# Graph network: adjacency tiles loaded by converting transfers from GpSimd

### What is the reference?

```python
h = maximum(layernorm(x), 0)                 # x (2048, 256) float32
Af = adj.astype(float32)                     # adj (2048, 2048) int32, 0 or 1
state = h
for _ in range(5):
    s_in  = state @ in_W.T + in_b
    s_out = state @ out_W.T + out_b
    a_in, a_out = Af @ s_in, Af.T @ s_out
    a = concat([a_in, a_out, state])
    r = sigmoid(a @ r_W.T + r_b)
    z = sigmoid(a @ z_W.T + z_b)
    h_hat = tanh(concat([a_in, a_out, r * state]) @ h_W.T + h_b)
    state = (1 - z) * state + z * h_hat
x = x + tanh(state @ o1_W.T + o1_b) @ o2_W.T + o2_b
h = maximum(layernorm(x), 0)
s = Af @ h[:, 0]
x = x + relu(h @ w_self.T + s[:, None] * sum(w_neigh, axis=1)[None, :])
```

### What does the change do?

The adjacency is loaded by transfers issued from GpSimd that convert int32 to float16 on the way and write straight into `A16`, each with a semaphore of its own. Four are issued at the very start, eight more after GpSimd's constants, and the last four when x has been turned and split, ahead of GpSimd's third degree addition. SyncE's queue holds only x, the weights and the biases. TensorE's transposes and GpSimd's additions wait for the transfers themselves. ScalarE still runs its activation with the row sum over each tile, now from `A16` to one of four scratch buffers in `work`; VectorE's use of a tile still waits for that.

```diff
-        a_in = work[:, 0:8 * 1024].bitcast(I32).rearrange("p (b n) -> p b n", b=2)
+        adj_again = work[:, 0:4 * 2048].rearrange("p (b n) -> p b n", b=4)
...
-        adj_loaded = [sem(f"adj_loaded{b}") for b in range(2)]
+        adj_loaded = [sem(f"adj_loaded{it}") for it in range(TILES)]
...
-            for it in range(TILES):
-                if it >= 2:
-                    sp.wait_ge(adj_cast, it - 1)
-                sp.dma_start(a_in[:, it % 2, :], adj[it * P:(it + 1) * P, :]).then_inc(adj_loaded[it % 2], 16)
-                if it == EARLY - 1:
-                    load_gate_weights()
-                if it == 3:
-                    for q, src in enumerate((r_b, z_b, h_b)):
-                        sp.dma_start(gate_b[:, 2 * q:2 * q + 2],
-                                     src.rearrange("(m p) -> p m", p=P)).then_inc(biases_loaded, 16)
-                    sp.dma_start(o1b[:, :], o1_b.rearrange("(m p) -> p m", p=P)).then_inc(biases_loaded, 16)
+            load_gate_weights()
+            for q, src in enumerate((r_b, z_b, h_b)):
+                sp.dma_start(gate_b[:, 2 * q:2 * q + 2],
+                             src.rearrange("(m p) -> p m", p=P)).then_inc(biases_loaded, 16)
+            sp.dma_start(o1b[:, :], o1_b.rearrange("(m p) -> p m", p=P)).then_inc(biases_loaded, 16)
...
         @block.gpsimd
         def _(pool):
+            def load_adj(it):
+                pool.dma_start(A16[:, it, :], adj[it * P:(it + 1) * P, :]).then_inc(adj_loaded[it], 16)
+
+            for it in range(4):
+                load_adj(it)
             nc.gpsimd.memset(ident[:, :], 0.0).then_inc(ident_zeroed, 1)
...
             nc.gpsimd.memset(deg_out[:, :], 0.0).then_inc(deg_added, 1)
+            for it in range(4, TILES - 4):
+                load_adj(it)
             for it in range(TILES):
+                if it == 2:
+                    pool.wait_ge(x_turned, CHUNKS)
+                    pool.wait_ge(node_split, 2 * CHUNKS)
+                    for late_tile in range(TILES - 4, TILES):
+                        load_adj(late_tile)
...
-                pool.wait_ge(adj_cast, it + 1)
+                pool.wait_ge(adj_loaded[it], 16)
                 pool.wait_ge(deg_added, it + 1)
...
             def cast(it):
-                act.wait_ge(adj_loaded[it % 2], 16 * (it // 2 + 1))
-                if it == TILES - 4:
-                    act.wait_ge(x_turned, CHUNKS)
-                    act.wait_ge(node_split, 2 * CHUNKS)
-                nc.scalar.activation(A16[:, it, :], a_in[:, it % 2, :], ACT.Copy,
+                act.wait_ge(adj_loaded[it], 16)
+                if it >= 4:
+                    act.wait_ge(adj_cast, it - 3)
+                nc.scalar.activation(adj_again[:, it % 4, :], A16[:, it, :], ACT.Copy,
                                      accum_out=deg_col[:, it:it + 1]).then_inc(adj_cast, 1)
...
             def turn_adj(it):
-                pe.wait_ge(adj_cast, it + 1)
+                pe.wait_ge(adj_loaded[it], 16)
```

### What does the profiler show before the change?

How to read it: one execution, slowest core, us unless ns; L and a number is a source line. 1 busy time by engine, 2 the same in 40 slices (tenths; PEclk the granted TensorE clock), 3 DMA queues, 4 the chain that set the end, 5 groups by cost and what they waited for, 6 DMA issues and landing times.

```text
span 1180.3 us, 13946 instructions
## 1 busy us (share of the span) xinstructions
PE 1129.3 (96%) x5770; PEld 554.7 (47%) x5770; DVE 569.2 (48%) x899; ACT 307.7 (26%) x446; POOL 72.5 (6%) x44
## 2 busy tenths in 40 slices
PE   2489999999999999999999999999999999999997
PEld 2365444445444444544444454444445444444466
DVE  7999334355333435433333543333454333335586
ACT  4365212122221112222111221211122111112254
POOL 4663000000000000000000000000000000000300
PEclk9799999999999999999999999999999999999998
DMA  8352000000000000000000000000000000000302
GB/s 314 140 192 94 1 1 1 1 1 1 2 1 1 1 1 1 1 1 1 1 1 1 1 1 1 1 1 1 1 1 1 1 1 1 1 1 1 112 2 72
DMA packets 12989, 28.07 MB, mean 24 GB/s; under 512 B 2304, under 2 KB 10112, under 8 KB 10880
## 3 DMA queue, kind: packets, MB, share of 16 engines
q1 hardware_dynamic: 12928, 27.14, 6.5%
HBM read 25.04 MB, written 2.10 MB: 23 GB/s over the span
## 4 chain that ended last, share of the span: by engine, by line
PE 88%; DVE 10%; DMA 1%; issue 0%; ACT 0%; SPq 0%; DVEq 0%
PE psum L929 45%; PE psum L1036 38%; DVE A L615 2%; PE psum L1069 1%; DVE AT L679 1%; PE psum L1105 1%; PE psum L1164 1%; DVE deg_in L663 1%; DVE AT L659 1%; DMA A<-x_dram 1%; DVE state_n L639 1%; DVE A L906 1%; PE psum L1207 0%; DVE rowmax L654 0%; DVE A L618 0%
## 5 line engine op out<-in xcount | busy, mean ns | idle before, releaser
L1036 PE MATMUL psum<-work,W 128*128 128x512 f16 x2160 | 474.2, 379 | 0.0
L1036 PEld LDWEIGHTS psum<-work,W 128*128 128x128 f16 x2160 | 211.3, 98 | 251.9
L929 PE MATMUL psum<-AT,state_n 128*128 128x512 f16 x1280 | 283.9, 379 | 0.6 <-DVE work L748 0.6
L929 PE MATMUL psum<-A,state_n 128*128 128x512 f16 x1280 | 283.0, 379 | 0.1
L748 DVE SCALAR_TENSOR_TENSOR work<-psum,u_scale,work 128x512 f16<-128x512 f32 x80 | 59.8, 751 | 349.1 <-ACT work L431 349.0
L929 PEld LDWEIGHTS psum<-AT,state_n 128*128 128x128 f16 x1280 | 125.1, 98 | 152.0 <-DVE work L748 1.6
L929 PEld LDWEIGHTS psum<-A,state_n 128*128 128x128 f16 x1280 | 125.0, 98 | 148.5 <-DVE state_n L639 0.5
L765 DVE SCALAR_TENSOR_TENSOR psum<-deg_in,c_gate,psum 128x512 f32<-128x512 f16 x120 | 90.4, 753 | 146.3 <-PE psum L1036 146.3
L431 ACT ACTIVATE work<-psum,u_scale 128x512 f16<-128x512 f32 x80 | 54.6, 687 | 389.1 <-PE psum L929 388.7
L446 ACT ACTIVATE psum<-psum,gate_b,inv 128x512 f32<-128x512 f32 x80 | 60.0, 750 | 193.1 <-DVE psum L767 193.1
L767 DVE SCALAR_TENSOR_TENSOR psum<-deg_out,c_gate,psum 128x512 f32<-128x512 f16 x120 | 90.7, 756 | 4.3
(11 more groups left out here) (123 smaller groups left out, 563.8 us busy)
## 6 DMA issues: line engine op xcount, KB each, us to landing
work<-adj_dram SPq DMA_DIRECT2D x16, 1024.0 KB, 4.8
A<-x_dram SPq DMA_DIRECT2D x8, 512.0 KB, 7.9
out_dram<-A SPq DMA_DIRECT2D x8, 256.0 KB, 2.1
AT<-L_gnn_r_W_dram SPq DMA_DIRECT2D x1, 768.0 KB, 13.3
AT<-L_gnn_z_W_dram SPq DMA_DIRECT2D x1, 768.0 KB, 14.2
AT<-L_gnn_h_W_dram SPq DMA_DIRECT2D x1, 768.0 KB, 14.4
A<-L_gnn_o_W_dram SPq DMA_DIRECT2D x2, 256.0 KB, 3.5
AT<-L_gnn_in_W_dram SPq DMA_DIRECT2D x1, 256.0 KB, 13.9
```

What stands on the lines that cost most here:

```text
L929: last = mm(bank[g], state_n[:, part, jt, f * P:(f + 1) * P], adj_moving(g, jt, c), start=(jt == 0 and part == HI), stop=(jt == TILES - 1 ...
L1036: last = mm(bank[b], W16[:, wp, q, k, m * P:(m + 1) * P], src, start=(first and i == 0 and j == 0), stop=(final and i == len(kts) - 1 and ...
```

### What were the times without the change?

| what | value |
|---|---|
| time, median of 3 runs | 1187.77 us (1187.19 to 1188.47) |
| span of the profiled execution | 1180.3 us |
| PE busy | 1129.3 us (96%) |
| DVE busy | 569.2 us (48%) |
| ACT busy | 307.7 us (26%) |
| POOL busy | 72.5 us (6%) |
| chain that ended last | PE 88%, DVE 10%, DMA 1% |
| DMA, read from HBM | 25.04 MB |

### What happened to the run time?

Change in run time: +1.8%.

| | before | after |
|---|---|---|
| time, median | 1187.48 us (1186.20 to 1188.47, 4 runs) | 1207.15 us (1206.93 to 1207.74, 4 runs) |
| ratio to before | | 1.018, 95% interval 1.0154 to 1.0205 |
| span of the profiled execution | 1180.3 us | 1205.1 us |
| u_scale written, end of the first stage | 114.20 us | 139.66 us |
| from there to the end | 1066.1 us | 1065.4 us |

The kernel is about 20 us slower, and all of it lies in the first stage. The runs of the kernel before fall into two groups, near 1181 us and near 1187 us, for a reason that no trace here shows, and its profiled execution (span 1180.3 us) belongs to the lower one, so the two traces differ by 24.8 us and the medians by 19.7 us.

What follows compares the result with a forecast made beforehand. The prediction took VectorE, held up by GpSimd's degree additions, to set the end of the first 115 us. Its terms, -4.3 - 3.6 + 2.5 - 2 + 3 = -4.4 us, led to 1183.5 us, range 1173 to 1199.

Steps and rivals of the forecast that it cites:

- the first 115 us decide and the five steps stay: Whole kernel: the change acts only in the first 115 us; the five steps behind them stay as they are.
- VectorE sets the end of the stage: First stage: VectorE, not the adjacency, sets the end, held up by GpSimd's degree additions; no size of its own.
- The third addition: VectorE's scalings of x: GpSimd's third degree addition leaves them, 4.3 us saved.
- The fourth: Splits of x: GpSimd's fourth degree addition leaves them, 8.49 us less an estimated 4.9 us undisturbed, 3.6 us saved.
- Both are made later: Tiles 1 to 7: the third and fourth additions run beside VectorE's work there, an estimated 2.5 us given back.
- Late in the stage 2 us saved: Late first stage: GpSimd runs ahead, so fewer small diagonal products are held up, 2 us saved.
- x beside four adjacency tiles: Start of kernel: x loads while four adjacency tiles come on another queue, charged 3 us.
- Slow converting transfers, slow issuing and late last tiles: First-stage loads: with x 8 us late and last tiles some 8 us behind, +9 us, 1197 us; any slowdown over 0.2%: 0.31.

### Why was the prediction wrong?

The main cause is double. First, x comes 17.8 us later (the inverse root, which needs all of x, starts at 31.24 us instead of 13.41), because the adjacency transfers on a second queue take most of the DMA engines' time; with them held back until x had landed, the changed kernel took 1187.2 instead of 1207.2 us. Second, GpSimd's degree additions run back to back and hold up VectorE for 19.1 us more in the middle of the stage, from its first copy of a turned tile to its seventh; with additions of two columns instead the changed kernel took 1176.7 us. Savings of 3.9 + 3.9 + 2.8 + 1.0 = 11.6 us stand against these 36.9 us, which gives, but for rounding, the 25.5 us by which the first stage ends later between the traces; the medians differ by 19.7 us. (The terms of the prediction add up to 1183.4 us from 1187.8, not 1183.5; nothing hangs on that.)

Point by point:

- That the first 115 us decide and the five steps stay: right. From the end of the stage the traces have 1066.1 us before and 1065.4 after.
- That VectorE sets the end of the stage and GpSimd's additions hold it up: right up to 113.6 us, and more so than forecast. From there to 136.4 us the chain that ended last runs through TensorE's transposes and products.
- The third addition no longer stands beside VectorE's scalings of x, said to save 4.3 us: right, 3.9 us (12.85 to 8.97). The fourth no longer stands beside the splits of x, 3.6 us: right, 3.9 us (8.49 to 4.62).
- Both are made later, beside VectorE's work, at a price of 2.5 us: this step failed. I counted the two additions that moved, not the rhythm of all fourteen. Before, an addition started when ScalarE had converted a tile, and then GpSimd stood idle until the next tile, so in the middle of the stage VectorE's small diagonal product, 0.24 us long, met no addition. Once all tiles lie ready, the next addition starts as soon as the last one ends or VectorE's product is through. VectorE has two operations in each tile that wait for the end of an addition, that product and the scaling of a unit of weights, so a tile takes two additions of 2048 columns, 8.5 us (copies at 72.81, 81.34 and 89.87 us), where before it took about 5. Five of the six products in the middle took 4.03, 4.04 or 2.35 us, the length of an addition of 2048 or 1152 columns, instead of 0.25. Measured price: 19.1 us, of which the products are 15.6 and the weight scalings 3.5. With the additions started by ScalarE's pass over the tile again, and nothing else changed, the kernel took 1198.9 us, 8.3 less.
- Late in the stage 2 us saved, as the additions are done early: right in direction, 1.0 us. VectorE's products after the seventh copy fell from 7.9 to 1.7 us in all, but then TensorE ended last: from the seventh copy to the end of the stage it is 28.4 us, and 28.4 us with additions of two columns too. A saving that I left out, 2.8 us, came just before the middle, where two products had taken 4.21 us and took 0.41.
- x beside four adjacency tiles, charged with 3 us: the mechanism was right, the size failed: 17.8 us. GpSimd issues not four but twelve tiles by 10.6 us, and the DMA engines share by packets, not by bytes. x comes in packets of 1 KB, and an adjacency row is one packet with 8 KB to read. From 6 to 29 us, while both queues had work, 1119 packets of the adjacency passed and 1124 of x, one for one, and the adjacency had 87.6% of the engines' time against 18.0% (the times of packets overlap a little). With x read in pieces of 4 KB (its rows then stand in another order), and the same tiles beside it, its fourth statistics started at 14.05 us instead of 29.38 and the kernel took 1194.2 us. The Trainium skill, "DMA: Bandwidth & Descriptors", section "Queues, rings and completion order", says that each DMA engine takes turns between its queues packet by packet. The trace agrees, as far as the packets that the profile counts are those.
- Slow converting transfers, slow issuing and late last tiles, named as the way to slower: none of it happened. Twelve issues took GpSimd 2.30 + 4.26 us, a tile took the DMA engines 2.6 us against 2.8 before, and no tile was late behind the transposes. So the case for slower stood on the wrong reasons, except for the late x, and that was put at 8 us where 17.8 came; the additions were not in it.

How GpSimd's additions hold up VectorE is told by the Trainium skill, "SBUF — State Buffer", section "Who interferes with whom": VectorE in its two-port modes, which tensor_scalar can enter, and GpSimd share one pair of ports, and whoever comes first keeps it for the whole instruction while the other waits. The runs agree: the diagonal product, a tensor_scalar, took 4.03 us beside additions of 4.2 us, 2.35 us beside those of 1152 columns, and 0.25 us with additions of two columns.

With x loaded first and the additions started by ScalarE's pass the kernel took 1179.3 us, ratio to before 0.9943 (0.9922 to 0.9964). So most of both costs can be taken away, and then the change is a small gain (between the traces 2.8 us). Two costs are left in it: the middle of the stage still takes 38.5 us instead of 29.2, and TensorE waits for the weights, which stand behind x in SyncE's queue and land beside the adjacency; with x first alone this wait was 9.7 us, and the first copy of a turned tile by VectorE waited 4.1 us behind it. What it would bring to load the weights ahead of the adjacency too was not run.

### What carries over to other kernels?

When transfers leave a queue, what stands on the critical path loses its place at the front: look at what is loaded first, count packets on both sides and not bytes, and hold the bulk back until the critical load has landed. Then look at what stands behind it, here the weights, as that is what waits next. A wait that costs nothing may be what keeps GpSimd and VectorE apart; before it is removed, ask what GpSimd does when it never has to wait, and price each short VectorE operation on the path at the rest of an addition.

### What did the runs show of the hardware?

- A DMA that converts int32 to float16 cost the 16 DMA engines no more than a plain one of the same 1 MB read: 2.6 us of their time a tile against 2.8. GpSimd's issue of one took 0.56 us.
- A VectorE product of 0.25 us takes the full length of GpSimd's addition, 4.03 us, when both keep meeting, and the two engines fall into step: 8.5 us a tile, two additions of 2048 columns long.
- Two queues with work at the same time passed their packets one for one, at either size of the packets of x: 1124 of 1 KB beside 1119 with 8 KB to read, and 266 of 4 KB beside 271. So loads of 2 MB took until 29 us in packets of 1 KB, and until 14 us in packets of 4 KB.
